# A graph and LSTM kernel: the first two row groups of the second graph layer in halves and in float32, normalised by ScalarE alone

**Profiler page.** One profiled execution on the slowest core, in us unless ns is written; L12 is line 12 of the kernel. 1 busy time (PEld: TensorE's weight loads), 2 busy tenths in 40 slices (PEclk: granted clock), 3 DMA queues, 4 the chain that ended last, 5 costly groups with the idle time before them and its releaser, 6 DMA issues.

```text
span 454.2 us, 6481 instructions
## 1 busy us (share of the span) xinstructions
PE 426.2 (94%) x2273; PEld 360.3 (79%) x2273; DVE 348.9 (77%) x747; ACT 316.0 (70%) x529; POOL 91.4 (20%) x194
## 2 busy tenths in 40 slices
PE   4999987987799999999899999999999999999994
PEld 3767873446698989887688888899999898888783
DVE  6997976788677765459999877777868886867575
ACT  3876848918696888779989776757766656454453
POOL 4999200004579952000000000000000000000000
PEclk9999999996999999999999999999999999999997
DMA  7900000000000000000000000000000010111103
GB/s 251 320 23 1 1 0 1 0 1 0 0 1 2 1 2 1 0 1 0 1 1 2 0 0 1 0 1 1 2 0 25 23 48 0 48 31 41 46 25 92
DMA packets 17301, 11.30 MB, mean 25 GB/s; under 512 B 587, under 2 KB 17142, under 8 KB 17270
## 3 DMA queue, kind: packets, MB, share of 16 engines
q1 hardware_dynamic: 17270, 10.90, 8.2%
HBM read 6.71 MB, written 4.19 MB: 24 GB/s over the span
## 4 chain that ended last, share of the span: by engine, by line
PE 71%; DVE 11%; POOL 7%; ACT 7%; issue 2%; DMA 1%; ACTq 0%; POOLq 0%; DVEq 0%
PE ps L479 20%; PE ps L480 20%; PE ps L481 20%; PE ps L613 5%; POOL normed L419 3%; PE ps L697 2%; PE ps L503 1%; POOL lnt L447 1%; PE ps L815 1%; DVE lnst L1214 1%; DVE h_lo L1566 1%; DVE gate L1659 1%; DVE gate L1546 1%; DVE lnst L1249 1%; DVE st L1305 1%
## 5 line engine op out<-in xcount | busy, mean ns | idle before, releaser
L1043 ACT ACTIVATE gate<-ps,lbias 128x512 f32<-128x512 f32 (+2 forms) x248 | 144.7, 656 | 69.5 <-PE ps L481 66.8
L479 PE MATMUL ps<-h_hi,wl_hi 128*128 128x512 f32 (+3 forms) x256 | 94.5, 369 | 1.3 <-DVE h_lo L1566 1.3
L480 PE MATMUL ps<-h_lo,wl_hi 128*128 128x512 f32 (+3 forms) x256 | 93.9, 367 | 0.0
L481 PE MATMUL ps<-h_hi,wl_lo 128*128 128x512 f32 (+3 forms) x256 | 93.7, 366 | 0.0
L479 PEld LDWEIGHTS ps<-h_hi,wl_hi 128*128 128x128 f32 x256 | 48.4, 189 | 9.7 <-DVE h_lo L1566 2.0
L1661 DVE TENSOR_TENSOR gate<-gate 128x512 f32<-128x512 f32 (+2 forms) x35 | 21.3, 610 | 42.5 <-ACT gate L1043 42.5
L481 PEld LDWEIGHTS ps<-h_hi,wl_lo 128*128 128x128 f32 x256 | 48.4, 189 | 6.9
L480 PEld LDWEIGHTS ps<-h_lo,wl_hi 128*128 128x128 f32 x256 | 48.3, 189 | 6.2
L479 PE MATMUL ps<-mid_hi,wl_hi 128*128 128x512 f32 (+3 forms) x148 | 53.2, 359 | 0.0
L481 PE MATMUL ps<-mid_hi,wl_lo 128*128 128x512 f32 (+3 forms) x148 | 52.2, 353 | 0.0
L480 PE MATMUL ps<-mid_lo,wl_hi 128*128 128x512 f32 (+3 forms) x148 | 52.2, 352 | 0.0
(11 more groups left out here) (192 smaller groups left out, 926.7 us busy)
## 6 DMA issues: line engine op xcount, KB each, us to landing
out_dram<-x_row SPq DMA_DIRECT2D x16, 256.0 KB, 2.3
x_row<-in_x_dram SPq DMA_DIRECT2D x3, 1024.0 KB, 11.2
raw_l<-in_L_gnn_Wih_dram SPq DMA_DIRECT2D x4, 256.0 KB, 6.0
raw_l<-in_L_gnn_Whh_dram SPq DMA_DIRECT2D x3, 256.0 KB, 4.9
x_row<-in_x_dram SPq DMA_DIRECT2D x2, 256.0 KB, 3.5
x_row<-in_x_dram SPq DMA_DIRECT2D x1, 512.0 KB, 5.3
raw_a<-in_adj_dram SPq DMA_DIRECT2D x1, 256.0 KB, 2.6
raw<-in_L_gnn_W_dram SPq DMA_DIRECT2D x2, 128.0 KB, 7.3
```

The lines of the kernel that those rows point to most:

```text
L479: pe.matmul(dst, w_hi, m_hi, start=start, stop=False, skip_group_check=True)
L480: pe.matmul(dst, w_hi, m_lo, start=False, stop=False, skip_group_check=True)
L481: return pe.matmul(dst, w_lo, m_hi, start=False, stop=stop, skip_group_check=True)
L1043: act.activation(gate[:, u % SLOTS, f, 0:cols], ps[:, bank_of(u, f), 0:cols], ACT.Tanh if f == 2 else ACT.Sigmoid, bias=lbias[:, col:col + ...
```

**Timings so far.**

| what | value |
|---|---|
| median of 3 runs | 457.42 us (457.41 to 457.55) |
| the profiled execution's own time | 455.98 us |
| its span | 454.2 us |
| mean granted TensorE clock | 0.983 of full |
| TensorE busy | 426.2 us, 94% of the span |
| VectorE, ScalarE, GpSimd busy | 348.9, 316.0, 91.4 us (77%, 70%, 20%) |
| chain that ended last | TensorE 71%, VectorE 11%, GpSimd 7%, ScalarE 7% |

**Reference program.**

```python
h = relu(layernorm(x))
x = x + L0(h, adj)     # A_hat h W1', batchnorm, relu, W2', batchnorm
h = relu(layernorm(x))
x = x + L1(h, adj)     # relu(adj (h Wg0 + bg0)), relu(adj (h Wg1 + bg1)), then LSTMs over windows of 1 to 4 nodes
```

**Patch.** Groups 0 and 1 of the second layer both go in halves, through their aggregation. GpSimd works out their root and shift but no tiles; ScalarE normalises all four tiles of a half and applies Relu in the same instruction, into the float32 tile s_t. TensorE aggregates them with adj in float32 (a float32 copy, adj_f) in one product in place of three fp32r ones. The later groups stay as they are, but their steps are ordered anew on TensorE, ScalarE and VectorE, and their semaphore counts go by whole(g). The last three LSTM weights are transposed into banks 3, 0 and 1, and their heads are written ahead of the second batch normalisation; the copy of the last z2 group goes behind the first four y_col halves.

```diff
+        adj_f = at("adj_f", [P, TT, N], F32, AT_S + 12 * KIB)
...
+        def whole(g):
+
+            return 2 * g + 2 if g < 2 else g + 3
+
+        LSTM_BANK = {4: 3, 5: 0, 6: 1}
...
-            for h in range(2):
-                v, less_mean = (half_rows(lnt[:, 0, t, :], h) for t in (4, 5))
-                root_, shift_ = half_rows(rstd[:, 0, :], h), half_rows(shift[:, 0, :], h)
-                pool.wait_ge(st_ready, FIRST_STATS + h + 1)
+            for g, h in ((g, h) for g in range(2) for h in range(2)):
+                v, less_mean = (half_rows(lnt[:, g, t, :], h) for t in (4, 5))
+                root_, shift_ = half_rows(rstd[:, g, :], h), half_rows(shift[:, g, :], h)
+                pool.wait_ge(st_ready, FIRST_STATS + 2 * g + h + 1)
                 link(pool.tensor_tensor(root_, v, minus_half, ALU.pow))
                 pool.tensor_tensor(shift_, less_mean, root_, ALU.mult).then_inc(stat_ready, 1)
-                pool.wait_ge(stat_ready, FIRST_STATS + h + 1)
-                pool.wait_ge(y_ready, 2)
-                for b in range(h * HB, (h + 1) * HB):
-                    last = pool.tensor_scalar(normed2[:, 0, 0, b, :], x_row[:, b, 0, :],
-                                              rstd[:, 0, b:b + 1], shift[:, 0, b:b + 1], ALU.mult, ALU.add)
-                last.then_inc(n_ready, 1)
-            for g in range(1, NG):
+            for g in range(2, NG):
                 k = g % 2
-                layernorm_stats(FIRST_STATS + g + 1, lnst[:, k, :, :], [lnt[:, k, t, :] for t in range(6)], rstd[:, k, :], shift[:, k, :],
-                                FIRST_TILES + g if g > 1 else 0)
-                normalise(normed2, FIRST_TILES + g + 1, g, rstd[:, k, :], shift[:, k, :], FIRST_TAILS + g)
+                layernorm_stats(FIRST_STATS + whole(g) - 1, lnst[:, k, :, :], [lnt[:, k, t, :] for t in range(6)],
+                                rstd[:, k, :], shift[:, k, :], FIRST_TILES + g - 3 if g >= 4 else 0,
+                                FIRST_TILES + whole(g - 2) if g < 4 else 0)
+                normalise(normed2, FIRST_TILES + whole(g - 2) + 1, g, rstd[:, k, :], shift[:, k, :],
+                          FIRST_TAILS + g - 3 if g >= 4 else 0)
...
+                        last = pe.transpose(ps[:, LSTM_BANK.get(n, n), q * P:(q + 1) * P], raw_l[:, n, q, :], ident[:, :])
...
-            for h in range(2):
-                pe.wait_ge(y_ready, h + 1)
+            for k, h in ((k, h) for k in range(2) for h in range(2)):
+                pe.wait_ge(y_ready, 2 * k + h + 1)
+                if (k, h) == (1, 1):
+                    pe.wait_ge(wl_done, 5)
                 for t in range(TT):
                     for b in range(HB):
                         first = (h * HB + b) * N + t
-                        last = pe.transpose(ps[:, 4 + h, (t * HB + b) * D:(t * HB + b + 1) * D],
-                                            y_col[:, 0, first:first + N - t:TT], ident[:, :])
+                        last = pe.transpose(ps[:, (4, 2)[k] + h, (t * HB + b) * D:(t * HB + b + 1) * D],
+                                            y_col[:, k, first:first + N - t:TT], ident[:, :])
                 last.then_inc(y_ps, 1)
-            pe.wait_ge(y_ready, 3)
-            pe.wait_ge(z2_sb, 2 + NG)
-            rows_again(1, 6)
-            pe.wait_ge(y_ready, 4)
-            pe.wait_ge(x1_ready, 2)
-            rows_again(0, 4)
-            pe.wait_ge(wl_done, NMAT)
-            pe.wait_ge(n_tail, FIRST_TAILS + 1)
-            aggregate(0, adj_hi, adj_lo, agg2_ps, range(0, HB))
-            pe.wait_ge(y_ready, 5)
-            pe.wait_ge(x1_ready, 3)
-            rows_again(1, 6)
-            pe.wait_ge(n_tail, FIRST_TAILS + 2)
-            aggregate(0, adj_hi, adj_lo, agg2_ps, range(HB, GB))
-
-
+
+            def first_aggregate(k, h):
+
+                pe.wait_ge(n_head, FIRST_TILES + 2 * k + h + 1)
+                for b in range(h * HB, (h + 1) * HB):
+                    for m in range(TT):
+                        rows = slice((m * GB + b) * D, (m * GB + b + 1) * D)
+                        last = pe.matmul(ps[:, 2 * k + h, (b % 2) * N:(b % 2 + 1) * N], s_t[:, k, rows], adj_f[:, m, :],
+                                         start=m == 0 and b % 2 == 0, stop=m == TT - 1, skip_group_check=True)
+                last.then_inc(agg2_ps, 1)
+
+            def rows_first(g, bank):
+
+                pe.wait_ge(y_ready, whole(g))
+                rows_again(g % 2, bank)
...
-                pe.wait_ge(x1_ready, 4 + k)
                 for c in range(2):
                     last = pe.matmul(ps[:, 4 + 2 * k + c, :], ident_r[:, :], wl_hi[:, 0, :, :].rearrange("p q c -> p (q c)"),
                                      start=True, stop=True, skip_group_check=True)
                 last.then_inc(whole_bank, 1)
 
+            pe.wait_ge(z2_sb, 2 + NG)
+            rows_first(2, 6)
+            pe.wait_ge(x1_ready, 2)
             write_whole(0)
+
+            pe.wait_ge(wl_done, 6)
+            first_aggregate(0, 0)
+            pe.wait_ge(wl_done, NMAT)
+            first_aggregate(0, 1)
+            first_aggregate(1, 0)
             first_weights(0, 0)
-            rows_ahead(0, 0)
-            aggregate_rows(0, 1)
+            pe.wait_ge(agg2_tail, 2)
+            rows_first(3, 0)
+            first_aggregate(1, 1)
+            pe.wait_ge(x1_ready, whole(2))
             write_whole(1)
-            second_weights(0, 0, True)
+            second_weights(0, 0, 3)
             first_weights(0, 1)
-            rows_ahead(0, 1)
+            pe.wait_ge(agg2_tail, 4)
+            rows_first(4, 2)
             second_aggregate(0, 0)
-            second_weights(0, 1, True)
+            pe.wait_ge(u_tail, 2)
+            rows_first(5, 0)
+            second_weights(0, 1, 4)
+            pe.wait_ge(x1_ready, whole(5))
             aggregate_rows(1, 0)
             second_aggregate(0, 1)
...
-            lstm_head(4, ps[:, 0, :])
-            act.wait_ge(last_stats, 2)
-            act.activation(z2[:, NG - 1, :], both(6), ACT.Copy).then_inc(z2_sb, 1)
+            for n in range(CHUNKS, NMAT):
+                lstm_head(n, ps[:, LSTM_BANK[n], :])
             act.wait_ge(bn2_ready, 1)
...
+            def first_aggregated_head(k, c):
+
+                act.wait_ge(agg2_ps, 2 * k + c + 1)
+                act.activation(g_hi[:, k, c * BANK:(c + 1) * BANK], ps[:, 2 * k + c, :], ACT.Copy).then_inc(agg2_head, 1)
...
                     batchnormed(i + 3, 1)
 
-            for h in range(2):
+            def first_batchnormed(k, h):
+
                 cols = slice(h * BANK, (h + 1) * BANK)
-                act.activation(y_col[:, 0, cols], z2[:, 0, cols], ACT.Identity,
+                act.activation(y_col[:, k, cols], z2[:, k, cols], ACT.Identity,
                                bias=sh_a[:, 2:3], scale=sc_a[:, 2:3]).then_inc(y_ready, 1)
-            batchnormed(0, 1)
-            for n in range(5, NMAT):
-                lstm_head(n, ps[:, n % 4, :])
+
+            def first_rows(k, h):
+
+                tiles = s_t[:, k, :].rearrange("p (t b d) -> p t b d", t=TT, b=GB)
+                act.wait_ge(stat_ready, FIRST_STATS + 2 * k + h + 1)
+                for b in range(h * HB, (h + 1) * HB):
+                    for t in range(TT):
+                        m = t * GB + b
+                        last = act.activation(tiles[:, t, b, :], x_row[:, k * GB + b, t, :], ACT.Relu,
+                                              bias=shift[:, k, m:m + 1], scale=rstd[:, k, m:m + 1])
+                last.then_inc(n_head, 1)
+
             for k in range(2):
-                batchnormed(1, k)
-            for h in range(2):
-                act.wait_ge(stat_ready, FIRST_STATS + h + 1)
-                for b in range(h * HB, (h + 1) * HB):
-                    m = GB + b
-                    last = act.activation(normed2[:, 0, 1, b, :], x_row[:, b, 1, :], ACT.Identity,
-                                          bias=shift[:, 0, m:m + 1], scale=rstd[:, 0, m:m + 1])
-                last.then_inc(n_act, 1)
-                act.wait_ge(n_act, FIRST_TILES + h + 1)
-                act.wait_ge(n_ready, FIRST_TILES + h + 1)
-                act.activation(s_hi[:, 0, :].rearrange("p (t b d) -> p t b d", t=TT, b=GB)[:, :, h * HB:(h + 1) * HB, :],
-                               half_tiles(normed2[:, 0, :, :, :], h), ACT.Relu).then_inc(n_head, 1)
+                for h in range(2):
+                    first_batchnormed(k, h)
+            act.wait_ge(last_stats, 2)
+            act.activation(z2[:, NG - 1, :], both(6), ACT.Copy).then_inc(z2_sb, 1)
+            batchnormed(1, 0)
+            first_rows(0, 0)
+            seed_1(0, 0)
+            first_rows(0, 1)
+            batchnormed(1, 1)
+            first_aggregated_head(0, 0)
+            first_rows(1, 0)
+            first_aggregated_head(0, 1)
+            first_rows(1, 1)
+            first_aggregated_head(1, 0)
+            first_weights_out(0, 0)
             batchnormed(2, 0)
```

(178 more changed lines are left out.)

**After the run.** Change in run time: -0.86%.

The kernel takes 453.24 us (median of 4 runs, 452.74 to 454.09) against 457.42 us: a ratio of 0.9914, 95% interval 0.9895 to 0.9933, so 4.2 us by the medians and 0.9% by the ratio. The profiled execution took 452.96 us against 455.98, with a span of 450.6 us against 454.2.

A forecast was written before the change was run, and what follows sets the result against it. TensorE's waits in the second layer's opening were taken to bound the kernel: 3.6 us idle saved, 0.8 work added, 0.3 LSTM tail saved, plus the 0.68 wait: 3.8 us, a little held back; predicted 454.0 us, range 451.8 to 457.2.

The forecast's parts named there:

- TensorE is nearly dense behind the stage, so what it gains here stays: Behind the second layer's opening, roughly 100 to 147 us: TensorE nearly dense to the end, so its lead should stay.
- the 0.68 us wait that followed later: TensorE's wait at 147.08: should vanish, as VectorE gets its row additions done in time.
- Of 5.2 us idle 1.6 remain: TensorE's waits in the second layer's opening: of 5.2 us idle about 1.6 remain schedule, giving 3.6.
- The half clock makes the float32 products dear: 1.6 us, and 0.8 us net of more work: Aggregations at clock 0.50, 107.7 to 114.7: float32 costs some 1.6 us over three passes; work grows 0.8 net.
- Sixteen float32 products in 6.31 us: Trace row pricing the four float32 aggregations: about 1.6 us a half at full clock, estimated 3.0 at half clock.
- The LSTM weight tail leaves the chain, 0.3 us: Ahead of the second batch normalisation: an LSTM weight tail leaves the chain, saving 0.3 us.
- The way to the other side: half clock until 121, ScalarE alone delivers late, 459 us: Second layer's opening: new waits keep half clock, twelve of sixteen float32 products cost double; about 459 us; slower: chance 0.10.
- What ScalarE's solo is worth: First two groups: ScalarE instead of GpSimd does 16 tiles, 0.39 us each, in four pieces of 1.6 us.

**Why the prediction was right, and where steps of it missed.**

The kernel got 4.2 us faster (457.42 to 453.24 us); 3.4 were forecast. The main cause: for the first two row groups the float32 product makes two passes of every half needless, ScalarE's rounding to s_hi (0.63 us) and VectorE's remainder s_lo (0.76 us), which stood between the statistics and TensorE and in the way of each other's next step (times for a half of 128x512). With float32 alone undone, halves and order kept, the kernel took 456.17 us (ratio 0.9980, 0.9966 to 0.9994, against 0.9914 with it), and the way from the first half transpose to the first LSTM instruction grew from 89.8 to 93.4 us. That is 3.6 of the 4.85 us by which the change shortens it. It was not the clock: with float32 undone and TensorE kept busy by transposes that nobody reads, so that the clock was full but for some 3 us, the way was 93.57 us. The other 1.3 us (94.67 to 93.38) belong to the halves of group 1, the new order and the LSTM weights together; they were not taken apart.

This division says what float32 is worth once halves and order are there. The other way round was not run: the kernel before with float32 alone. The chain of waits of the kernel before has 7 us of GpSimd on it (root, shift and six tiles of the whole group 1), that of the changed kernel 1.3 us, so the halves may be what lets float32 pay. Nor was another place for the two passes tried in VectorE's and ScalarE's order once float32 was undone; a better one might cost less than 3.6 us.

- **TensorE is nearly dense behind the stage, so what it gains here stays.** Right. The gain is 4.91 us at the first second-layer weight products (0.95 of it are row transposes that only moved behind them) and 4.85 us at the first LSTM instruction, and the 0.68 us wait that followed later was gone, as forecast. It was gone with float32 undone too, so the order or the halves removed it.
- **Of 5.2 us idle 1.6 remain.** The sum of the idle time was mis-sized: 3.4 us are left in the stage (1.38 for the y_col of group 2, 1.99 for ScalarE's halves), because ScalarE and VectorE hand four halves to each other in turn. So 1.8 us of idle time went, not 3.6.
- **The half clock makes the float32 products dear: 1.6 us, and 0.8 us net of more work.** This step failed. It took the 0.50 stretch from 107.7 to 114.7 as time that the chain pays for, and let the changed kernel run into the same. In the profile of the changed kernel the clock is full there, and TensorE's own work up to the first weight products is 14.81 us against 17.90: without the 0.95 us of transposes that moved, 2.1 us less, where 0.8 more were forecast. And in the kernel before the slow clock had cost next to nothing: with TensorE filled so that the clock stayed at 1.00, the kernel before took 456.04 against 457.04 us (ratio 0.9991, 0.9971 to 1.0011), its way 94.58 against 94.67 us, and the time that TensorE saved came back as waits (for s_lo of group 1, 2.4 us in place of 1.46) or went into the filling. The medians differ by 1.0 us, but the interval of the ratio includes 1. TensorE did not set the pace there: from 102.16 to 122.68 the chain of waits of the kernel before runs over ScalarE, VectorE and GpSimd alone. That the total came near the measured one is therefore partly luck: too much idle time was taken off and too much work put on, and the two errors worked against each other.
- **Sixteen float32 products in 6.31 us.** This was misread. The row has 16 records, but a product leaves two, so it shows eight, and slow ones near the start of the kernel: at 20.15 in the same trace 16 such records take 3.62 us. A half of four came to 1.89 to 1.99 us at full clock from first start to last end, where the forecast said 1.6; its 3.0 at half clock was not measured, as none of these halves ran at half clock in a profile.
- **The LSTM weight tail leaves the chain, 0.3 us.** From the end of the last product ahead of the second batch normalisation to the first half transpose it is 3.88 us before (99.15 to 103.03) and 3.66 us after (100.28 to 103.94): right in kind, 0.2 us in size.
- **The way to the other side: half clock until 121, ScalarE alone delivers late, 459 us.** The clock stayed full, and the waits for ScalarE's halves, 1.99 us together, were less than what went. The kernel with float32 undone did have half clock from 105.7 to 119.3, and with TensorE filled, so that the clock was full until 119.9, its way was no shorter (93.57 against 93.38 us).
- **What ScalarE's solo is worth.** The forecast priced it with the rest, at 0.39 us a tile. With GpSimd sharing the tiles again the way was 89.64 us against 89.82 with ScalarE alone, so in the stage it is worth nothing: four tiles on ScalarE (1.64 us) last about as long as two tiles and the Relu pass (1.5 us). The measured times are 454.49 against 453.24 us, with overlapping intervals (0.9916 to 0.9959 and 0.9895 to 0.9933); in the trace that difference lies behind the last addition, while the output is written. Whether it belongs to the change stays open.

The profiled span shortens by 3.6 us and not by 4.85 because of what happened outside the stage. In the changed kernel's profile the clock fell at 72 us, after a wait of 2.73 us that both kernels have, and that cost 1.7 us: the 56 product records behind the wait took 25.99 us against 24.30. The clock fell there in the profiles of the changed kernel and of all four kernels made from it (25.99 us in each), and in none of the three of the kernel before and its two filled forms (24.30 us in each); why is open. Against it stand a lead of 0.6 us that the changed kernel had before that wait, whose cause is open too, and the 0.2 us of the LSTM weight. At the end the last 12 transposes took 2.80 us at half clock against 1.92.

The Trainium skill, "TensorE: Matmul & The Clock Gate", section "HAM oscillation — how this bites in real kernels", advises for thin matmuls to restructure the loop so that TensorE stays warm. Here keeping it warm by itself gave nothing measurable (ratio 0.9991), as TensorE was waiting for others at either clock; the measurement decides for this stage. The Trainium skill, "FP8 and Floating Point Precision", section "TensorE Precision Notes", has true float32 take four passes. The trace agrees roughly: four float32 products (eight records, the last of 0.38 us) last 1.89 us, so they start 0.43 us apart, where fp32r products of the same shape start 0.12 us apart.

**What to carry to other kernels.**

Before a product is split into cheaper parts, or kept split, count the passes that make the parts. Where the stage waits for ScalarE and VectorE, a product that is 0.2 us dearer on TensorE and saves 1.4 us of passes a half wins. (The 0.2 us: from the first product of the fourth half to the weight products, with only a fill of two banks between, it is 2.18 us with float32 and 1.98 with three fp32r products.) Where TensorE is dense, as behind this stage, no run here tried it; the passes off TensorE would then have to be on the chain to be worth it. And a slow clock in the trace is a cost only if TensorE is what the others wait for: look whether the chain of waits has TensorE on it, or fill it and see whether the waits grow by what the clock gives.

**What the runs showed of the hardware.**

- Useless transposes in an idle stretch hold the granted clock up: in the kernel before, 18 of them (2.13 us) ahead of the stage moved the fall of the clock from 104.7 to 107.8, and 38 in three places kept it at 1.00 from 100 to 120.
- The wait alone does not decide a fall. After the same wait of 2.7 us the clock fell in the profiles of five kernels and stayed in those of three; at 105.7, after the same wait and the same work on TensorE, it fell with float32 undone and not in the changed kernel.
- A float32 product of 128x256 leaves two matmul records in the trace (16 products, 32 records), an fp32r one leaves one.
